# A fused LayerNorm, similarity counter and low-rank FFN on eight cores: the arrival stage reordered, softplus moved behind the gelus, column sums by padded stationaries

### What is the reference?

```python
xn = (x - mean(x)) / sqrt(var(x) + 1e-5)                 # x: [16, 2048, 1024], each of 2048 tokens
normed = xn * rsqrt(maximum(sum(xn * xn), 1e-12))
sim = einsum('bnd,bmd->bnm', normed, normed)             # 2048 x 2048 for each sequence
counter = softplus(sum(relu(sim), -1) @ W1 + b1)         # W1: [1, 1024]
attn = concatenate([xn, counter], -1) @ W2               # W2: [2048, 1024]
ffn = gelu((xn @ U1) @ V1 + b1f) @ U2 @ V2 + b2          # rank 256, width 4096
out = x + attn + ffn
```

### What was edited?

What it does, in five parts:

- The arrival of batch 0: the scales `1/sqrt(var + eps)` are made for one tile each (tiles 0 to 3) and then for two, with a square root on ScalarE and no refining step; GpSimd makes the bias and splits the norms into two bfloat16 parts. The norms' square roots are made for four tiles. VectorE no longer waits for all the small constants, which are loaded later, by the queue of SyncE; only the identity comes early. The weight loads of GpSimd's queue stand between its small steps. Transposes are issued one tile ahead, between rows.
- The column sums use a stationary of 128 columns from a zero-padded buffer, two of its columns nonzero, so that all strips are one accumulation; splits have two parts instead of three.
- One copy by VectorE takes all strips; VectorE makes all four copies to `bc`.
- Softplus of a group stands behind that group's gelus, in quarters; the output group takes token matmuls of four halves first, then the rank matmuls, then the counter matmuls by quarters. `cf` has one buffer.
- The last tile's store is split into halves and issued by SyncE.

```diff
-BATCHES = ((0, 2), (2, 4), (4, 8), (8, 12), (12, 16))
+SCALES = ((0, 1), (1, 2), (2, 3), (3, 4), (4, 6), (6, 8), (8, 10), (10, 12), (12, 14), (14, 16))
 # VectorE
-        e.wait_ge(const_in, 64)
+        def scale_square(n):
+            j0, j1 = SCALES[n]
+            _, var = moments(0, j0, j1)
+            e.wait_ge(bn_done[0], j1)
+            settle(e.tensor_scalar(out=columns(a2, j0, j1, 0), in0=var, scalar1=1e-5, scalar2=None, op0=ADD))
+            e.reciprocal(columns(i2, j0, j1, 0), columns(a2, j0, j1, 0)).then_inc(inv_square, 1)
+                for i in range(4):
+                    tile_stats(i)
+                    scale_square(i)
+                r_squared(0)
+                tile_stats(4)
+                tile_stats(5)
+                scale_square(4)
                 sim_row(0, 0)
...
             e.wait_ge(strips_full, b + 1)
-            e.tensor_copy(crows[0:3, :], qbank[0][0:3, :]).then_inc(strip0_copied, 1)
+            e.tensor_copy(crows[:, :], qbank[0][:, :]).then_inc(strips_copied, 1)
+            for g in range(4):
+                bc_copy(b, g)
             for t in range(NT):
-                if t + 1 < NT:
-                    soft_in(b, t + 1, 0)
-                    soft_in(b, t + 1, 1)
+                for q in range(4):
+                    soft_in(b, t, q)
...
                 e.tensor_copy(qT[:, 0:512], qbank[0][:, :]).then_inc(qc_done[0], 1)
+                for q in range(4):
+                    soft_out(b, t, q)
...
+                for i in range(4 * t, 4 * t + 4):
+                    out_tile(b, i)
 # ScalarE
+        def inv_root(n):
+            j0, j1 = SCALES[n]
+            e.wait_ge(inv_square, n + 1)
+            e.activation(out=nr[0][:, j0:j1], in_=i2[:, j0:j1], func=AFT.Sqrt).then_inc(inv_done, 1)
         for b in range(NB):
-            projected(b, 0)
-            e.wait_ge(strips_full, b + 1)
-            for g in range(1, 4):
-                e.copy(crows[32 * g:32 * g + 3, :], qbank[0][32 * g:32 * g + 3, :]).then_inc(strips_copied, 1)
...
-            soft(b, 0, 0)
-            e.wait_ge(cb_full[1], b + 1)
-            e.copy(bc[:, 1536:2048], qbank[1][:, :]).then_inc(cb_copied[1], 1)
-            projected(b, 3)
-            soft(b, 0, 1)
+            for t in range(NT):
+                projected(b, t)
             for t in range(NT):
                 gelu_table()
...
                 e.copy(qT[:, 512:1024], qbank[1][:, :]).then_inc(qc_done[1], 1)
-                if t + 1 < NT:
-                    soft(b, t + 1, 0)
-                    soft(b, t + 1, 1)
+                for q in range(4):
+                    soft(b, t, q)
 # TensorE
-            e.matmul(qbank[0][32 * k:32 * k + 3, 0:w], rs3[b][:, 3 * i:3 * i + 3],
-                     hbf[CH[b, i, k] % 4][:, 0:w], start=(i == 4 * k + 1), stop=last,
+            at = 96 + 128 * i - 32 * k
+            e.matmul(qbank[0][:, 0:w], rpad[:, at:at + 128],
+                     hbf[CH[b, i, k] % 4][:, 0:w], start=(i == 1), stop=last,
                      skip_group_check=True)
+                    if i < 15:
+                        transposes(0, i + 1)
+                    if i in (2, 5, 8, 11):
+                        r_rows(0, i // 3)
+        def out_group(b, t):
+            first = [(i, h) for i in (4 * t, 4 * t + 1) for h in range(2)]
+            for i, h in first:
+                out_tokens(b, t, i, h)
+            if b == 0:
+                transposes(1, 4 * t)
+                transposes(1, 4 * t + 1)
...
+            for i, h in first:
+                out_ranks(b, t, i, h)
+            for q in range(4):
+                e.wait_ge(cf_done, 4 * (4 * b + t) + q + 1)
+                for i, h in first:
+                    out_counters(b, t, i, h, (2 * q, 2 * q + 1))
...
 # GpSimd
+        def bias(n):
...
+            e.tensor_scalar(out=minus, in0=m2[:, j0:j1, 0], scalar1=-1.0, scalar2=None,
+                            op0=MUL).then_inc(mean_minus, 1)
+            e.wait_ge(mean_minus, n + 1)
+            e.wait_ge(inv_done, n + 1)
+            e.tensor_tensor(out=minus, in0=minus, in1=nr[0][:, j0:j1], op=MUL).then_inc(stat_done[0], 1)
```

More of the change, by code:

```diff
@@ L92, in build_program @@
     stage = sb("stage", [128, 12 * 1024])
-    cf = [sb(f"cf{i}", [128, 8 * 512], BF16) for i in range(2)]
+    cf = sb("cf", [128, 8 * 512], BF16)
     xntok = [sb(f"xntok{i}", [128, 1024], BF16) for i in range(2)]
@@ L111, in build_program @@
     biasn = [sb(f"biasn{i}", [128, 16]) for i in range(2)]
-    rs3 = [sb(f"rs3{i}", [128, 16 * 3], BF16) for i in range(2)]
+    rpad = sb("rpad", [128, 96 + 16 * 128], BF16)
     cpart = sb("cpart", [128, 64])
     csum = sb("csum", [128, 16])
-    cd = sb("cd", [128, 16])
-    c3 = sb("c3", [128, 16 * 3], BF16)
+    c2 = sb("c2", [128, 16 * 2], BF16)
     tiny = sb("tiny", [128, 2])
+    rcol = rpad[:, 96:96 + 2048].rearrange("p (i w) -> p i w", w=128)
     hbf = [hb[:, i * 512:(i + 1) * 512] for i in range(4)]
@@ L122, in build_program @@
     slots = [stage[:, i * 1024:(i + 1) * 1024] for i in range(12)]
-    z32 = [stage[:, (6 + 2 * h) * 1024:(8 + 2 * h) * 1024] for h in range(2)]
-    zb = stage[:, 10 * 1024:12 * 1024].bitcast(BF16)
+    z32 = [slots[6 + q] for q in range(4)]
+    zb = [stage[:, (10 * 2 + q) * 512:(10 * 2 + q + 1) * 512].bitcast(BF16) for q in range(4)]
     sbank = [ps(f"s{i}", [128, 512]) for i in range(4)]
@@ L141, in build_program @@
     v_col = sem("v_col")
-    pre_sqrt = sem("pre_sqrt")
-    sqrt_done = sem("sqrt_done")
+    inv_square = sem("inv_square")
+    inv_done = sem("inv_done")
+    r_square = sem("r_square")
+    r_done = sem("r_done")
     stat_done = [sem(f"stat_done{i}") for i in range(2)]
@@ L154, in build_program @@
     strips_full = sem("strips_full")
-    strip0_copied = sem("strip0_copied")
     strips_copied = sem("strips_copied")
     cb_full = [sem(f"cb_full{i}") for i in range(2)]
-    cb_copied = [sem(f"cb_copied{i}") for i in range(2)]
+    cb_copied = sem("cb_copied")
     z_ready = sem("z_ready")
@@ L167, in build_program @@
     st_done = [sem(f"st_done{i}") for i in range(4)]
+    p_split = sem("p_split")
+    mean_minus = sem("mean_minus")
+    last_stored = sem("last_stored")
     R = ring_table()
@@ L213, in sync_program @@
             tile_in(0, i, i % 12)
+        for dst, src in ((w1c, W1), (b1c, b1), (fb1c, fb1)):
+            e.dma_start(out=dst[:, :], in_=src[:, :]).then_inc(const_in, 16)
+        e.dma_start(out=b2b[:, :], in_=b2bc).then_inc(b2_in, 16)
         for n in range(4):
@@ L234, in sync_program @@
             residual(n)
+        for h in range(2):
+            e.wait_ge(out_done, 63 + h)
+            e.dma_start(out=out[1, 15 * 128:16 * 128, h * 512:(h + 1) * 512],
+                        in_=slots[res_slot(31)][:, h * 512:(h + 1) * 512]).then_inc(last_stored, 16)
+        e.wait_ge(last_stored, 32)
     def tensor_program(e):
@@ L245, in transposes, with r_rows @@
             ins.then_inc(tb_full[bank], 1)
[L247 to L250, removed]
+        def r_rows(b, m):
+            e.wait_ge(r_split[b], m + 1)
+            if 4 * b + m > 0:
+                e.wait_ge(rb_copied, 4 * b + m)
             if b == 1:
[L252 to L257, removed]
+                e.wait_ge(qc_done[1], m + 1)
+            for j in range(4):
+                at = 96 + 128 * (4 * m + j)
+                for s in range(2):
+                    ins = e.matmul(qbank[1][:, j * 128:(j + 1) * 128],
+                                   rpad[:, at + s:at + s + 1].to_broadcast([128, 128]),
+                                   identbf[:, :], start=(s == 0), stop=(s == 1))
             ins.then_inc(rb_full, 1)
@@ L277, in sims @@
             pend = []
+            if b == 0:
+                transposes(0, 0)
             for i in range(16):
@@ L402, in out_half, with out_ranks @@
                          start=(dc == 0), stop=False)
[L403 to L406, removed]
-                         start=False, stop=False)
+        def out_ranks(b, t, i, h):
+            bank, s_ = R["out", b, i, h][0], i % 4
+            for rc in range(2):
+                e.matmul(sbank[bank][:, :], qT[:, rc * 512 + s_ * 128:rc * 512 + (s_ + 1) * 128],
+                         v2sb[:, rc * 1024 + h * 512:rc * 1024 + h * 512 + 512],
+                         start=False, stop=False)
@@ new lines, in out_counters @@
+        def out_counters(b, t, i, h, dcs):
+            bank, s_ = R["out", b, i, h][0], i % 4
+            for dc in dcs:
+                ins = e.matmul(sbank[bank][:, :], cf[:, dc * 512 + s_ * 128:dc * 512 + (s_ + 1) * 128],
+                               w2sb[:, (8 + dc) * 1024 + h * 512:(8 + dc) * 1024 + h * 512 + 512],
+                               start=False, stop=(dc == DC - 1))
+            if dcs[-1] == DC - 1:
+                ins.then_inc(s_full[bank], 1)
+        def out_group(b, t):
+            first = [(i, h) for i in (4 * t, 4 * t + 1) for h in range(2)]
+            for i, h in first:
```

(91 more changed lines are left out.)

296 lines of the change are left out of this document (113 added, 183 removed).

### What did one profiled run look like?

One profiled execution on the slowest core, in us unless ns is written; L12 is line 12 of the kernel. 1 busy time (PEld: TensorE's weight loads), 2 busy tenths in 40 slices (PEclk: granted clock), 3 DMA queues, 4 the chain that ended last, 5 costly groups with the idle time before them and its releaser, 6 DMA issues.

```text
span 758.3 us, 10394 instructions; the slowest of 8 cores (753.1 to 758.3 us)
## 1 busy us (share of the span) xinstructions
PE 690.0 (91%) x3416; PEld 315.0 (42%) x3416; DVE 303.4 (40%) x664; ACT 331.6 (44%) x412; POOL 106.9 (14%) x86
## 2 busy tenths in 40 slices
PE   0558999969999999999999999978999999999995
PEld 0433444324444444444445444323444444444442
DVE  1646533466148438423522433355027028013011
ACT  0553510387718816744711000167816825734700
POOL 0600030000131041033014000000032033033010
PEclk9868999979999999999999999998999999999998
DMA  8999840003235233524423100000032022033011
GB/s 261 233 179 158 142 169 0 1 1 116 107 112 177 102 140 140 167 102 158 133 108 132 36 1 1 1 0 1 0 123 100 1 111 111 1 111 111 1 55 56
DMA packets 25121, 69.40 MB, mean 92 GB/s; under 512 B 2672, under 2 KB 7792, under 8 KB 25072
## 3 DMA queue, kind: packets, MB, share of 16 engines
q1 hardware_dynamic: 11520, 41.95, 16.4%
q0 software_dynamic: 12832, 26.22, 14.3%
q10 hardware_dynamic: 720, 0.58, 0.2%
HBM read 61.40 MB, written 16.78 MB: 103 GB/s over the span
## 4 chain that ended last, share of the span: by engine, by line
PE 88%; DVE 4%; issue 3%; ACT 3%; DMA 2%; ACTq 0%; DVEq 0%; POOL 0%; POOLq 0%
PE s L323 15%; PE q L364 15%; PE s L400 15%; PE s L405 15%; PE s L356 14%; PE s L342 4%; PE s L411 4%; PE tb L243 2%; PE q L264 2%; DMA fb1c<-fb 2%; DVE bnout L476 1%; DVE bnout L477 1%; PE q L255 1%; ACT xntok L694 1%; PE tb L348 1%
## 5 line engine op out<-in xcount | busy, mean ns | idle before, releaser
L787 ACT ACTIVATE hb<-s,fb1c 128x512 bf16<-128x512 f32 x256 | 172.0, 688 | 101.7 <-PE s L356 101.3
L364 PE MATMUL q<-hb,u2sb 128*128 128x512 bf16 x512 | 150.8, 384 | 14.2 <-ACT hb L787 14.2
L356 PE MATMUL s<-pT,v1sb 128*128 128x512 bf16 x512 | 151.1, 384 | 3.8 <-ACT pT L704 3.8
L323 PE MATMUL s<-xT 128*128 128x512 bf16 (+3 forms) x640 | 135.2, 359 | 0.0
L405 PE MATMUL s<-w2sb,cf 128*128 128x512 bf16 x512 | 121.0, 379 | 0.0
L400 PE MATMUL s<-w2sb,xT 128*128 128x512 bf16 x512 | 120.9, 379 | 0.0
L591 DVE TENSOR_TENSOR stage<-s,stage 128x512 f32<-128x512 f32 x64 | 44.2, 690 | 180.4 <-PE s L411 180.4
L826 POOL DMA_DIRECT2D out<-stage x32 | 18.3, 571 | 556.6 <-DVE stage L591 556.6
L530 DVE SCALAR_TENSOR_TENSOR hb<-s,bc 128x512 bf16<-128x512 f32 (+2 forms) x80 | 48.6, 611 | 90.4 <-PE s L323 89.6
L818 POOL TENSOR_TENSOR stage<-stage,b2b 128x1024 f32<-128x1024 f32 x32 | 75.4, 2359 | 63.4 <-DMA stage<-x 62.7
L364 PEld LDWEIGHTS q<-hb,u2sb 128*128 128x128 bf16 x512 | 50.3, 99 | 77.3 <-issue 19.3
(11 more groups left out here) (77 smaller groups left out, 432.4 us busy)
## 6 DMA issues: line engine op xcount, KB each, us to landing
stage<-x SPq DMA_DIRECT2D x80, 512.0 KB, 3.5
out<-stage POOLq DMA_DIRECT2D x32, 512.0 KB, 3.0
w2sb<-W POOLq DMA_DIRECT2D x8, 512.0 KB, 46.0
v1sb<-V POOLq DMA_DIRECT2D x4, 512.0 KB, 18.7
u2sb<-U POOLq DMA_DIRECT2D x4, 512.0 KB, 30.8
b2b<-b ACTq DMA_DIRECT2D x1, 512.0 KB, 14.4
u1sb<-U POOLq DMA_DIRECT2D x1, 512.0 KB, 10.6
v2sb<-V POOLq DMA_DIRECT2D x1, 512.0 KB, 58.9
```

What stands on the lines that cost most here:

```text
L323: ins = e.matmul(sbank[bank][:, 0:w], own[:, dc * 512 + s_ * 128:dc * 512 + (s_ + 1) * 128], other[:, dc * 512:dc * 512 + w], start=(dc == ...
L356: ins = e.matmul(sbank[bank][:, :], v1sb[:, rc * 4096 + fc * 128:rc * 4096 + (fc + 1) * 128], pT[t][:, rc * 512:(rc + 1) * 512], start=(rc ...
L364: ins = e.matmul(qbank[rc][:, :], u2sb[:, fc * 256 + rc * 128:fc * 256 + (rc + 1) * 128], hbf[fc % 4][:, :], start=(fc == 0), stop=(fc == 31))
L787: e.activation(out=hbf[fc % 4][:, :], in_=sbank[bank][:, :], func=AFT.Gelu_apprx_tanh, bias=fb1c[:, fc:fc + 1]).then_inc(s_free[bank], 1)
```

### How long did it take before?

| what | before |
|---|---|
| median of 3 runs | 757.21 us (756.92 to 757.36) |
| profiled execution | 760.15 us, span of its slowest core 758.3 us |
| spans of the eight cores | 753.1 to 758.3 us |
| TensorE busy | 690.0 us (91%) |
| VectorE busy | 303.4 us (40%) |
| ScalarE busy | 331.6 us (44%) |
| GpSimd busy | 106.9 us (14%) |
| share of TensorE in the chain that ended last | 88% |

### Did it help?

Faster: a run takes 7.9% less time than it did.

| | before | after |
|---|---|---|
| median | 757.07 us (756.11 to 757.36, 4 runs) | 697.25 us (697.12 to 698.01, 4 runs) |
| ratio to before | 1 | 0.9214 (95% interval 0.9198 to 0.9230) |
| span of the slowest core, profiled | 758.3 us | 695.7 us |
| granted clock, by core | 0.968 to 0.972 | 0.997 to 0.998 |
| PE busy | 690.0 us (91%) | 663.4 us (95%) |

The time fell by 60 us; 34 had been forecast, and the range ended at 712 us.

What follows compares the result with a forecast made beforehand. The prediction took TensorE to bound the kernel (busy 690 of 758.3 us), with gains in its gaps and slow stretch. 757.2 less 21 (arrival), 12 (gap behind the projections) and 1 (row broadcasts, last store) gave about 723 us, range 712 to 735.

Steps and rivals of the forecast that it cites:

- The start of TensorE: Arrival of batch 0: VectorE no longer waits for constants, so TensorE starts near 13 us instead of 23.16; 10 us gained.
- The rest of the arrival: From 23.16 to 80 us: 18 us of gaps and a granted clock of 0.76; 11 of the possible 27 us counted.
- VectorE's 25 us of statistics: Arrival: statistics still interleaved with the similarity rows, so only 11 of the possible 27 us were counted as gained.
- The gaps come from scales made in batches: From 23.16 to 80 us: TensorE's 18 us of gaps were put down to scales made in batches.
- From 80 us on it is saturated: TensorE after the early arrival: held to be saturated from 80 us on, so a gain before that reaches the end.
- The gap behind the projections: TensorE stood 14.4 us over both batches during softplus before the gelus; moving softplus behind them gains 12 us.
- Softplus behind the gelus costs the output group nothing: Output groups: softplus quarters of 1.9 us fit against 10 us of token and rank matmuls; no cost.
- The strongest case for a slower kernel: Eight output groups each held up 4 us (32 us), arrival gaining only 10 and gap 12: 767 us; slower given 0.03.
- The padded stationaries move the same columns and cost nothing: Column sums of the similarity stage: padding the stationaries moves the same columns, so no cost; no gain was counted.
- The last store and the two-part rows: Row broadcasts with two parts instead of three and a halved last store: about 1 us together.

### Why was the prediction right in direction and too small in size?

The main cause of the measured 60 us is that TensorE stands less: on the profiled cores it is idle for 32.3 us, start and end included, where it was idle for 68.3. The rest is work that takes less time, 663.4 us instead of 690.0: a column sum's weight load no longer stops it, which was not foreseen, and more of the work runs at the higher clock. By stage, the arrival gave 31.5 us (23.16 us to the first transpose became 11.04, and 112.74 us from there to the first projection became 93.40), the gaps behind the projections 12.5 us and the low clock that followed them 4.4. Batch 1's similarity stage gave 5.7 us, the tail 5.5 and the projections 2.4. A kernel with narrow column sums, the wait for the constants, scales in the old batches, the small steps on VectorE, softplus of each batch's first group ahead of its gelus, the whole last store on GpSimd's queue and the old start of the weight loads, all together, took 750.6 us against 697.3. That gives back 53 us of the 60, some 6 of them because its two gaps were longer than those of the kernel before.

Point by point:

- **The start of TensorE, forecast 10 us earlier: right, 12.1.** The prediction let the first tile's landing gate, put at 8 us with no row behind it, and TensorE start at 13. Measured, the statistics started at 6.80 us and TensorE at 11.04. With the wait for the constants put back alone, the kernel was 4.5 us slower for a start 6.5 us later.
- **The rest of the arrival, forecast 11 of a possible 27 us: 19.3, of which some 13 are what the term meant.** It was held that VectorE's 25 us of statistics would keep most of the gaps. They did: between the first transpose and the first projection TensorE stood for 18.5 us before and stands for 12.1, a gain of 6.4. Its work there fell from 94.3 to 81.3 us. Some 6 us of that are the column sums, which the term did not hold, and most of the other 7 is the clock (an estimate from the traces: 24 us of that work ran at the lower level before, 9 us do now, and half of the difference is saved). "The gaps come from scales made in batches" is not borne out: with the old batches put back alone, the kernel was 4.2 us slower, and TensorE stood for only 2.5 us more on this way. With the bias products and splits of the norms put back on VectorE alone, it was 8.7 us slower and TensorE stood for 5.9 us more.
- **"From 80 us on it is saturated": true of the busy time and misleading.** TensorE was busy for 55.63 of 55.90 us there, but each similarity tile with its column sum took 2.14 us where 1.94 do. A busy share of 1 says that nobody waited, not that the products follow each other as closely as they can.
- **The gap behind the projections, forecast 12 us: right, 12.5; what followed was left out.** The time from the first hidden product to the first product with U2 fell from 9.34 to 3.08 us in each batch. Left out was the clock: before, the first U2 products ran at 1.0 us for two instead of 0.59, with a granted clock of 0.50 over the first 3.5 us, and the two gelu groups behind the gaps took 28.57 and 27.58 us instead of 25.90. With softplus of the first groups put back ahead of the gelus, both the gap and the slow start returned, and the kernel was 21.6 us slower; the granted clock was 0.59 over the 3.5 us behind its gap of 12.98 us and 1.00 over the 3.5 us ahead of it. The Trainium skill ("TensorE: Matmul & The Clock Gate", section "HAM oscillation — how this bites in real kernels") says that the array's clock is halved when it has stood idle and that the work behind a stall then begins cold. These two traces agree.
- **Softplus behind the gelus costs the output group nothing: right.** TensorE waited for no counter. The later gelu groups took 25.90 us before and after, and all other groups and outputs together 0.7 us less than before. The strongest case for a slower kernel, 4 us in each of eight groups, did not come about.
- **"The padded stationaries move the same columns and cost nothing": the step that failed most plainly, a term put at nothing.** They gained 12 us, 6 in each batch's similarity stage. With 2-column stationaries put back alone, the kernel took 710.5 us against 697.3, and batch 1's similarity stage 71.89 us instead of 66.20. That is 0.16 us for each of 36 column sums. With a narrow stationary, its own load and the full load behind it start only with their products; with the padded one, both start 0.2 us ahead, under the product before. The Trainium skill ("TensorE: Matmul & The Clock Gate", section "LDWEIGHTS (loading the stationary operand)") counts a load's time by its columns. By that rule a narrow load is the cheaper one; the trace shows 0.08 us for it against 0.10 for the wide one, and the step was nevertheless 0.20 us longer, since the loads were not under the products before. The Trainium skill ("TensorEngine Tiling (Array Packing)", section "Restrictions") says that column tiling turns off fast weight load. What these runs show lost is not the load's speed, as a full load took 0.10 us in either kernel, but its early start.
- **The last store and the two-part rows, forecast 1 us: too small by the tail alone, 5.5.** From the last product to the end it was 8.7 us and is 3.2. With the whole store on GpSimd's queue again (in the kernel with all of the above undone) it was 9.0. Before, the program's end waited for a DRAIN of GpSimd that took 4.15 us and started only when the last store had landed; now it runs while the last tile is still being made.

Together: 34 us forecast and 60 measured, 62.6 on the profiled cores. The 28.6 between are, by rough shares, the column sums (12), the start and the rest of the arrival (4.5), the tail (4.5), the clock behind the gaps (4.4), the projections (2.4, not explained) and small differences (1). Of the first tile's start and the gap the prediction had the mechanism and nearly the size; what it lacked were four terms that it had put at nothing or at 1.

Open is what the arrival's last 12.4 us owe to the shorter chain of scales, the two-part split and the order of transposes: with all of the above undone, the first projection still came at 123.5 us, where the kernel before had it at 135.9. By the medians of the eight cores it is 9.1 us (122.8 against 131.9), so some 3 of the 12.4 belong to the one core profiled.

### What carries over to other kernels?

Price a gap of TensorE by its length and by the slow stretch behind it, and price a step on an engine in program order by what stands behind it, waits included, and not by its busy time. Where a few narrow stationaries stand between full ones, compare the start of each weight load with that of its product: if they coincide, padding the stationary with zeros is worth a trial. It needs outputs that may all be one accumulation, as the zeros write to the other strips of the bank too. Measure a stage's pitch (tile to tile) against the same stage without the small products before calling it saturated.

### What did the runs show of the hardware that was not expected?

- A 2- or 3-column weight load started only with its own product, and so did the full load behind it, also where its strip began at partition 0; a 128-column load in the same place started 0.22 us ahead. Cost: 0.20 us for a step with 512 moving columns (2.14 against 1.94 us), 12 us in the kernel.
- The end of the kernel is longer behind a store of GpSimd's queue. In the kernel before, the last 512 KB were issued at 751.0 us and landed 2.9 us after the issue, at 753.9; then GpSimd's DRAIN took 4.15 us, and the core ended at 758.3. With two halves on SyncE's queue, the second issued at 693.35 us and landing in 2.0 (median), it ended at 695.7: SyncE's own DRAIN took 0.01 us, and GpSimd's 4.07 us were over at 693.3.
- Moving 28 steps of about 0.2 us each from VectorE to GpSimd was worth 8.7 us, although VectorE was busy for under two thirds of that stage either way.
